# Grouped cross-attention with the keys on the partitions, in a kernel of eight layers on one core

**Profiler page.** One profiled execution on the slowest core, in us unless ns is written; L12 is line 12 of the kernel. 1 busy time (PEld: TensorE's weight loads), 2 busy tenths in 40 slices (PEclk: granted clock), 3 DMA queues, 4 the chain that ended last, 5 costly groups with the idle time before them and its releaser, 6 DMA issues. The chain is left out here.

```text
span 4412.2 us, 80365 instructions
## 1 busy us (share of the span) xinstructions
PE 3868.0 (88%) x30658; PEld 3396.8 (77%) x30658; DVE 2553.0 (58%) x6045; ACT 2113.2 (48%) x3596; POOL 1380.6 (31%) x1001
## 2 busy tenths in 40 slices
PE   7989538997899899699999958599999999999977
PEld 5777428886777799587787744499999999999976
DVE  6877664454666544466666657455555555555546
ACT  5877513332444344377777734244444444444433
POOL 2333103332000033111111104455555555555532
PEclk9999759998999999799999979799999999999988
DMA  4333106551000043332424214321111111111102
GB/s 128 107 104 113 43 27 180 169 134 39 1 1 1 24 133 97 126 103 97 145 97 143 80 58 137 81 66 44 43 39 61 49 43 38 52 49 47 43 1 76
DMA packets 184533, 333.11 MB, mean 75 GB/s; under 512 B 77148, under 2 KB 153628, under 8 KB 171020
## 3 DMA queue, kind: packets, MB, share of 16 engines
q1 hardware_dynamic: 184156, 327.99, 23.6%
HBM read 260.83 MB, written 67.13 MB: 74 GB/s over the span
## 5 line engine op out<-in xcount | busy, mean ns | idle before, releaser
L703 DVE CUSTOM_DVE_ANT_0 xh_soft<-xh_s,xh_mask 128x500 f32<-128x500 f32 x768 | 487.0, 675 | 143.7 <-PE xh_s L615 138.0
L625 PEld LDWEIGHTS xh_t<-tables,xh_soft 128*125 128x125 f32 x3072 | 372.1, 192 | 83.4 <-issue 40.3
L625 PE MATMUL xh_t<-tables,xh_soft 128*125 128x128 f32 x3072 | 413.5, 287 | 25.5 <-ACT xh_probsT L875 16.8
L868 ACT ACTIVATE xh_soft<-xh_soft,xh_neg_max 128x1500 f32<-128x1500 f32 x256 | 393.6, 1541 | 23.4 <-DVE xh_neg_max L711 23.4
L1351 DVE CUSTOM_DVE_ANT_0 xg_soft<-xg_s,xgw_mask 128x500 f32<-128x500 f32 x384 | 247.3, 677 | 271.3 <-PE xg_s L1261 270.0
L875 ACT ACTIVATE xh_probsT<-xh_t 125x512 f32<-125x512 f32 x640 | 339.1, 598 | 100.1 <-PE xh_t L625 100.0
L1399 ACT ACTIVATE xg_soft<-xg_soft,xg_neg_max 128x1500 f32<-128x1500 f32 x128 | 198.2, 1548 | 374.2 <-DVE xg_neg_max L1355 374.2
L902 POOL TENSOR_TENSOR xh_ctx_low<-xh_ctxT,xh_ctx_high 128x1000 fp32r<-128x1000 f32 x90 | 209.9, 2346 | 452.4 <-ACT xh_ctx_high L855 448.8
L1439 POOL TENSOR_TENSOR xg_soft<-xg_soft,xg_recip 128x1500 f32<-128x1500 f32 x128 | 344.0, 2688 | 10.0
L1285 PE MATMUL xg_o<-xg_probsT,xg_values 125*128 125x224 f32 x1536 | 303.0, 354 | 6.4 <-ACT xg_probsT L1406 5.4
L1285 PEld LDWEIGHTS xg_o<-xg_probsT,xg_values 125*128 125x128 f32 x1536 | 287.4, 191 | 7.3 <-ACT xg_probsT L1406 5.8
(11 more groups left out here) (518 smaller groups left out, 10570.8 us busy)
## 6 DMA issues: line engine op xcount, KB each, us to landing
xh_ctxT<-ctxT SPq DMA_DIRECT2D x32, 1500.0 KB, 8.6
xh_values<-ctx SPq DMA_DIRECT2D x16, 1500.0 KB
x_ctxT<-ctxT SPq DMA_DIRECT2D x16, 1500.0 KB, 22.2
x_ctx_rows<-ctx SPq DMA_DIRECT2D x16, 1500.0 KB
ctx_parts<-xh_ctx_high SPq DMA_DIRECT2D x16, 1500.0 KB, 11.0
ctx_parts<-xh_ctx_low SPq DMA_DIRECT2D x16, 1500.0 KB, 14.3
xgw_ctx_high<-ctx_parts SPq DMA_DIRECT2D x45, 500.0 KB, 3.9
xgw_ctx_low<-ctx_parts SPq DMA_DIRECT2D x45, 500.0 KB, 4.7
```

The lines of the kernel that those rows point to most:

```text
L625: mm = pe.transpose(bank[0:KC, i * 128:(i + 1) * 128], soft[m % 8][:, n * KC:(n + 1) * KC], ident)
L703: v.tensor_tensor_reduce(soft[m % 8][:, j * THIRD:(j + 1) * THIRD], bank[:, 0:THIRD], add, 1.0, -3.0e38, ALU.add, ALU.max, tops[g % 2][:, ...
L868: a.activation(soft[m % 8][:, :], soft[m % 8][:, :], ACT.Exp, bias=neg_max[:, m % RING:m % RING + 1], accum_out=sums[:, m % RING:m % RING ...
```

**Timings so far.**

| what | value |
|---|---|
| time, median of 3 runs | 4404.53 us (4403.17 to 4413.43) |
| profiled execution, its own time | 4413.98 us |
| its span | 4412.2 us |
| busy over the span | PE 88%, PEld 77%, DVE 58%, ACT 48%, POOL 31% |
| mean granted TensorE clock | 0.94 |
| first K matmul and last S matmul of the grouped stage | 2796.0 and 4251.4 us |
| ScalarE: key columns to the high part, 500 wide | 682 ns |
| ScalarE: square of 512 columns | 632 ns |
| ScalarE: exponential of 1500 columns | 1541 ns |
| GpSimd: product of 1500 columns | 2688 ns |

**Reference program.**

```python
q = (hidden_states @ Wq + bq).reshape(b, s, NH, HD).transpose(0, 2, 1, 3)
k = (encoder_hidden_states @ Wk + bk).reshape(b, se, NKV, HD).transpose(0, 2, 1, 3)
v = (encoder_hidden_states @ Wv + bv).reshape(b, se, NKV, HD).transpose(0, 2, 1, 3)
k = jnp.repeat(k, GROUPS, axis=1)
v = jnp.repeat(v, GROUPS, axis=1)
q = _rmsnorm(q, qn_w)
k = _rmsnorm(k, kn_w)
scores = jnp.einsum('bhsd,bhed->bhse', q, k) * scale
scores = scores + attention_mask[:, None, :, :]
probs = jax.nn.softmax(scores.astype(jnp.float32), axis=-1).astype(q.dtype)
out = jnp.einsum('bhse,bhed->bhsd', probs, v)
out = out.transpose(0, 2, 1, 3).reshape(b, s, NH * HD)
return out @ Wo
```

**Change tried.** Scores are computed with 125 keys on the partitions and 4 heads x 56 queries along the row (12 chunks, `soft` 125 x 12 x 224), so the transposes T are gone, and W takes `soft` as it stands. Keys are made transposed, with `wk` stationary and 500 columns moving, so KT is gone; the key norm is a scalar of the row in VectorE's step on the scores, and `kn_w` goes into the queries. Sums of squares over 128 partitions come from matmuls with ones (N), copied and transposed (NT). VectorE takes the maximum over the 12 chunks; two transposes (MT), a maximum, a diagonal matrix and a matmul with ones (BC) spread the negative maximum over the partitions, and VectorE adds it. GpSimd adds the 12 chunks of the exponential to one, a matmul with ones sums it (SM), and VectorE divides the weighed values. ScalarE alone copies V, and there is one group of 4 heads at a time (m = 4 b + g). The mask is transposed once in `grouped_queries`; stored queries lose their padding.

The diff, cut to the plan, the matmuls and the vector work (the code of T, KT, KS and of the row softmax, shown above, is deleted):

```diff
-                v.tensor_scalar(qn_w[:, :], core.column("x3_qn"), float(np.float32(1 / np.sqrt(128))), None,
-                                ALU.mult).then_inc(s["made"], 1)
+                v.tensor_scalar(qn_w[:, :], core.column("x3_qn"), float(np.float32(1 / np.sqrt(128))), core.column("x3_kn"),
+                                ALU.mult, ALU.mult).then_inc(s["made"], 1)
...
 def grouped_plan():
+    plan = [("V", (0, 0, j, c)) for j in range(3) for c in range(2)]
+        plan += [("K", (0, j, g)) for g in range(4)] + [("N", (0, j)), ("NT", (0, j))]
+    for b in range(B):
+        n = 4 * b
+        plan += [("S", n)] + [("W", n - 1), ("SM", n - 1)] * (b > 0) + [("MT", n)] + values(b, 1, 0, 0) + [("BC", n)]
+        plan += values(b, 1, 0, 1) + [("E", (n, 0))] + values(b, 1, 1, 0) + [("E", (n, 1))] + values(b, 1, 1, 1)
+        n += 1
+        plan += [("S", n), ("W", n - 1), ("MT", n)] + values(b, 1, 2, 0) + [("BC", n)] + values(b, 1, 2, 1) + [("E", (n, 0)), ("E", (n, 1))]
+        plan += [("Y", b // 2 - 1)] * (b > 0 and b % 2 == 0) + [("SM", n - 1)]
+        n += 1
+        plan += [("S", n), ("W", n - 1), ("MT", n)] + values(b + 1, 0, 0, 0) + [("BC", n)] + values(b + 1, 0, 0, 1) + [("E", (n, 0))]
+        plan += values(b + 1, 0, 1, 0) + [("E", (n, 1))] + values(b + 1, 0, 1, 1)
+        plan += [("SM", n - 1)]
+        n += 1
+        turn, shift, first, second = [("MT", n)], [("BC", n)], [("E", (n, 0))], [("E", (n, 1))]
+        if b + 1 < B:
+            k = [keys(b + 1, j, g) for j in range(3) for g in range(4)]
+            plan += [("S", n)] + k[0] + k[1] + k[2] + turn + k[3] + shift + k[4] + first + [("N", (b + 1, 0))] + k[5] + second
+            plan += [("NT", (b + 1, 0))] + k[6] + k[7] + k[8] + [("N", (b + 1, 1))] + k[9] + [("NT", (b + 1, 1))] + k[10] + k[11]
+            plan += [("N", (b + 1, 2)), ("W", n - 1), ("SM", n - 1), ("NT", (b + 1, 2))]
+            plan += values(b + 1, 0, 2, 0) + values(b + 1, 0, 2, 1)
+        else:
+            plan += [("S", n), ("W", n - 1)] + turn + shift + [("SM", n - 1)] + first + second + [("W", n), ("SM", n), ("Y", PAIRS - 1)]
+    return plan
...
+                def make_keys(b, j, g):
...
+                    bank, filled = sb.take(pe, ("k", b, j, g))
+                    at, cols = slice(j * THIRD, (j + 1) * THIRD), slice(g * 128, (g + 1) * 128)
+                    pairs = [pair for k in range(2) for pair in split_parts(
+                        parts["wk"][0][:, k, cols], parts["wk"][1][:, k, cols], ctx_high[:, k, at], ctx_low[:, k, at])]
+                    for k, (lhsT, rhs) in enumerate(pairs):
+                        mm = pe.matmul(bank[:, 0:THIRD], lhsT, rhs, start=(k == 0), stop=(k == len(pairs) - 1))
+                    mm.then_inc(filled, 1)
+
+                def square_sums(b, j):
...
+                    for g in range(4):
+                        mm = pe.matmul(bank[32 * g:32 * g + 32, 0:THIRD], ones[:, 0:32], squares[g][:, :], start=True, stop=True)
+                    mm.then_inc(filled, 1)
+                def turn_sums(b, j):
...
+                    for c in range(4):
+                        mm = pe.transpose(bank[0:KC, c * 128:(c + 1) * 128], square_sum[:, c * KC:(c + 1) * KC], ident)
+                    mm.then_inc(filled, 1)
...
                 def scores(m):
...
+                    q_high, q_low = (x[:, 4 * g:4 * g + 4, :].rearrange("p h q -> p (h q)") for x in (queries_high, queries_low))
+                    for i in range(HALF):
+                        bank, filled = sb.take(pe, ("s", m, i))
                         for d in range(2):
+                            cols = slice((2 * i + d) * KC, (2 * i + d + 1) * KC)
+                            for n, (lhsT, rhs) in enumerate(split_parts(keys_high[:, g, cols], keys_low[:, g, cols], q_high, q_low)):
+                                mm = pe.matmul(bank[0:KC, d * GROUP:(d + 1) * GROUP], lhsT, rhs, start=(n == 0), stop=(n == 2))
...
+                def turn_tops(m):
+                    pe.wait_ge(s["maxed"], m + 1)
+                    bank, filled = tb.take(pe, ("MT", m))
+                    for i in range(2):
+                        mm = pe.transpose(bank[0:2 * SQ, i * KC:(i + 1) * KC], tops[:, i * 2 * SQ:(i + 1) * 2 * SQ], ident[0:KC, 0:KC])
+                    mm.then_inc(filled, 1)
+                def spread_tops(m):
+                    pe.wait_ge(s["diag_ready"], m + 1)
+                    bank, filled = tb.take(pe, ("BC", m))
+                    pe.matmul(bank[0:KC, 0:GROUP], ones[0:2 * SQ, 0:KC], diag[:, :, :].rearrange("p i q -> p (i q)"),
+                              start=True, stop=True).then_inc(filled, 1)
+                def weigh(m):
+                    b, g = m // 4, m % 4
+                    pe.wait_ge(s["exp_done"], 2 * m + 2)
+                    if g % 2 == 0:
+                        sb.copied(pe, ("v", b, g // 2, 2, 1))
+                    bank, _ = ob.take(pe, m)
+                        mm = pe.matmul(bank[:, 0:GROUP], values[:, k, g * 128:(g + 1) * 128], soft[m % 2][:, k, :],
+                                       start=(k == 0), stop=(k == NKC - 1))
+                def total(m):
+                    pe.wait_ge(s["sum_ready"], m + 1)
+                    bank, filled = tb.take(pe, ("SM", m))
+                    pe.matmul(bank[:, 0:GROUP], ones[0:KC, :], added[:, 0, :], start=True, stop=True).then_inc(filled, 1)
...
+                        v.wait_ge(s["squared"], 4 * third_number(b, j) + g + 1)
+                        bank, copied = sb.get(v, ("k", *at))
+                        cols = slice(j * THIRD, (j + 1) * THIRD)
+                        v.scalar_tensor_tensor(out=keys_low[:, g, cols], in0=bank[:, 0:THIRD], scalar=bk_col[:, g:g + 1],
+                                               in1=whole(keys_high[:, g, cols]), op0=ALU.add, op1=ALU.subtract).then_inc(copied, 1)
...
+                        sums = bank[0:KC, :].rearrange("p (c g r) -> p c g r", c=4, g=4)[:, :, :, 0]
+                        v.tensor_scalar(var[:, :, :], sums, 1.0 / 128, 1e-6, ALU.mult, ALU.add).then_inc(copied, 1)
...
+                        for i in range(HALF):
+                            bank, copied = sb.get(v, ("s", m, i))
+                            for d in range(2):
+                                c = 2 * i + d
+                                if g == 0 and c % 4 == 0:
+                                    v.wait_ge(s["rstd_ready"], third_number(b, c // 4) + 1)
+                                done = v.scalar_tensor_tensor(
+                                    out=soft[m % 2][:, c, :].rearrange("p (h q) -> p h q", h=4),
+                                    in0=bank[0:KC, d * GROUP:(d + 1) * GROUP].rearrange("p (h q) -> p h q", h=4),
+                                    scalar=rstd[b % 2][:, c, g:g + 1], in1=again(maskT[:, c, :], 4), op0=ALU.mult, op1=ALU.add)
+                                done.then_inc(copied if d else s["masked"], 1)
+                        v.wait_ge(s["masked"], HALF * (m + 1))
+                        for i in range(HALF):
+                            sb.copied(v, ("s", m, i))
+                        v.tensor_reduce(tops[:, :], soft[m % 2][:, :, :].rearrange("p k q -> p q k"), AX.X, ALU.max).then_inc(s["maxed"], 1)
+                    elif op == "MT":
+                        bank, copied = tb.get(v, (op, at))
+                        v.tensor_reduce(neg_max[:, :], bank[0:2 * SQ, 0:2 * KC].rearrange("p (i k) -> p i k", i=2), AX.X, ALU.max,
+                                        negate=True).then_inc(copied, 1)
+                        tb.copied(v, (op, at))
+                        v.tensor_tensor(diag[:, :, :], again(ident[0:2 * SQ, 0:2 * SQ], 2), spread(neg_max[:, :], 2 * SQ),
+                                        ALU.mult).then_inc(s["diag_ready"], 1)
+                    elif op == "BC":
+                        bank, copied = tb.get(v, (op, at))
+                        for i in range(2):
+                            part = soft[at % 2][:, i * HALF:(i + 1) * HALF, :]
+                            v.tensor_tensor(part, part, again(bank[0:KC, 0:GROUP], HALF), ALU.add).then_inc(copied if i else s["shifted"], 1)
+                    elif op == "SM":
+                        bank, copied = tb.get(v, (op, at))
+                        v.reciprocal(recip[:, :], bank[:, 0:GROUP]).then_inc(copied, 1)
+                        tb.copied(v, (op, at))
+                        v.wait_ge(s["weighed"], at + 1)
+                        if at:
+                            v.wait_ge(s["out_done"], at)
+                        v.tensor_tensor(attended[:, :], ob.tiles[0][:, 0:GROUP], recip[:, :], ALU.mult).then_inc(ob.copied_sems[0], 1)
...
+                        bank, _ = sb.get(a, ("k", *at))
+                        n = third_number(b, j)
+                        a.activation(keys_high[:, g, j * THIRD:(j + 1) * THIRD], bank[:, 0:THIRD], ACT.Identity,
+                                     bias=bk_col[:, g:g + 1]).then_inc(s["keys_high"], 1)
```

(219 more changed lines are left out.)

169 lines of the change are left out of this document (37 added, 132 removed).

**Outcome.** Slower: a run takes 6.1% more time than it did.

The kernel takes 4675.53 us (4669.33 to 4688.13, 4 runs) against 4406.06 us before: 1.0613 times as long (95% interval 1.0587 to 1.0638), 269 us more. The profiled execution has a span of 4667.5 us. From the first matmul of keys or values to the last addition to `x`, the grouped stage took 1482 us before (2796.0 to 4277.7) and 1753 us after (2780.0 to 4533.0), so all of the difference lies there. (The two profiled executions as a whole differ by 255 us, since the stage began 16 us earlier in the one after.)

The account below looks back on a forecast made before the run. TensorE was taken to bound the grouped stage, at about 90 us a batch; 2.5 us won times 16 batches is 40 us, less about 10 for the last batch, giving 4375 us, between 4290 and 4470.

Parts of the forecast that it names:

- 1 to 3 us of new waits a batch: Grouped stage: new TensorE waits from the longer chain in each group, leaving 0 to 5 us won in most batches.
- its rival: Strips don't overlap and every group waits for VectorE's maximum and shift: 4 us a batch net, 4470 us; slower had 0.30.
- the maximum over 2688 elements: VectorE's maximum in each group's chain, entered as 2.9 us in the sum of about 13.5 us.
- the whole chain of a group, 13.5 us: VectorE's score steps, maximum, MT, BC and additions: 4.4 + 2.9 + 1.5 + 3 us, with latencies some 13.5, covered barely.
- 3 to 10 us a batch off TensorE: Grouped stage: matmuls and transposes removed, less those added, save TensorE 3 to 10 us of about 90 a batch.
- The forecast's price for a transpose: TensorE: twelve transposes take 1.42 us, priced at 0.11 each; 144 lost a batch make about 16 us.
- Waits at the keys: Fourth group: ScalarE needs 1.3 us a column block against TensorE's 1.37, plus the exponentials.
- 10 us a batch or 3: Twelve f32 ones-products of 500 columns: 10 us in a row, or about 3 us if their four column strips overlap.

**Why the prediction was wrong.**

**The main cause: an order between engines that was not followed through.** The forecast was 4375 us, a small gain, on 1 to 3 us of new waits a batch; the trace has 335 us of waits in TensorE where there were 22.5, some 21 us a batch more, and the kernel took 4675.53 us. The largest was in no term of the sum, nor in its rival. GpSimd's additions for the fourth group waited for a ones-product at the end of that group, since all groups shared one buffer for the sums; the key norms of the next batch, behind them in GpSimd's queue, came late; VectorE and then TensorE stood still, TensorE for 9.6 us in each of 15 batches, 144 us. With a second buffer for the sums alone the kernel took 4513.24 us, 162 us less. GpSimd was looked at as an engine with little to do, which it is (24% busy over the span), not as a queue that something else waits in.

**The second cause: a term mis-sized.** The sum had 2.9 us for the maximum over 2688 elements, an estimate for which it named no row of a reduction. It took 4.80 us, as the elements compared lie 896 bytes apart; read in rows, the same reduction took 2.95 us, and the kernel 4557.77 us (one run). With four elementwise steps in its place, and nothing else changed, the kernel took 4581.31 us, 94 us less. With both repairs, second buffer and elementwise maximum, it took 4414.96 us: the two causes are 261 of the 269 us. The Trainium skill (Advanced Engine Details and Errata, SBUF Cachelines) says that SBUF, the on-chip memory, has lines of 16 bytes and that accesses each on a different line pay a penalty; the 2.95 and 4.80 us agree. The reciprocal of the sums, 1.55 us a group on VectorE, was not priced at all; no run took it away.

**The chain was compared with the wrong cover.** The forecast set the whole chain of a group, 13.5 us, against 12 to 15 us of TensorE's work. In the changed kernel the chain from VectorE's first step on the scores to its last addition took 16.2 us (3504.21 to 3520.37), and with both repairs 13.2 us in the like group of another batch (3590.88 to 3604.03), close to the forecast. Yet MT, the transposes of the maxima, still waits 0.8 us there, because only the scores and the weighing of the group before, 9.3 us of TensorE's work (3588.60 to 3597.91), stand ahead of it, and the maximum ends 10.1 us after the scores began. This is read from the trace; no run moved MT.

**A wait costs more than its length.** After the wait of 9.6 us the granted clock was 0.50, the level of 1.2 GHz, until about 3575 us, some 4.7 us after the wait's end; the windows view of the changed kernel shows both levels:

```profile
3571.00:3575.00 4.00, 4.00 (x21) 4.00 (x20) 2.68 (x5) 1.01 (x2) 3.33 (x2) 0.50 0.00 0
3575.50:3579.50 4.00, 4.00 (x39) 4.00 (x38) 2.70 (x8) 0.60 (x1) 1.24 (x1) 1.00 0.00 0
```

At 1.2 GHz a values matmul starts every 0.213 us, at 2.4 GHz every 0.118; for the 18 at the low level that is 1.7 us a batch. It was so after each of the 15 long waits, and after some of MT's shorter ones as well: after one of 2.29 us at 3513.53 the clock fell, and came back at 3517.

```profile
3513.00:3517.00 4.00, 3.47 (x17) 3.43 (x17) 1.29 (x3) 0.20 (x1) 0.00 (x0) 0.57 0.00 0
3517.00:3521.00 4.00, 4.00 (x35) 4.00 (x34) 3.02 (x2) 2.63 (x5) 0.00 (x0) 1.00 0.00 0
```

The second buffer raised the stage's mean granted clock from 0.93 to 0.96, both repairs to 0.99, and the same 8512 records of matmuls were busy 1382, 1363 and 1322 us: about 60 of the 261 us that both repairs won lie there and not in the waits themselves.

**What held.** That the change takes 3 to 10 us a batch off TensorE: with both repairs PE's busy time in the stage is 1322 us against 1435 before, 7 us a batch less. (The forecast's price for a transpose is a little low: 1.42 us for twelve are 0.118 each, not 0.11, which makes the gain 4 to 11.) That waits would eat most of it held in kind, not in size: with both repairs 146 us of waits are left, about 8 us a batch more than before where 1 to 3 were forecast, and the kernel takes 4414.96 us, 1.0019 (1.0008 to 1.0029) of the one before. So the saving on TensorE is real, and the waits take all of it: 105 us of them for the longer softmax chain on VectorE, 41 us for ScalarE's squares of the keys and its copies of their sums. Waits at the keys were forecast too, from ScalarE's pace of 1.3 us a key block against TensorE's 1.37. The trace shows the tail rather than the pace: the longest, 1.48 us, comes behind the last block, while ScalarE does its two passes of 0.68 us over it, and shortly before ScalarE itself had waited for TensorE (0.30 and 0.45 us).

**What stays open.** Whether the last 146 us could be taken away by another order of the plan, and how much of them the reciprocal causes, was not tried. The trace shows it in one place: in the first group of each batch VectorE does the reciprocal and its product, 1.95 us, between TensorE's MT and the step that takes it up, and the ones-product that spreads the maxima then waits 1.1 us.

**What to carry to other kernels.**

When work moves to an engine with time to spare, follow its queue in program order: what each instruction waits for, where that stands in the others' order, and who waits for what is queued behind it. A buffer that is freed late in a long stage blocks all that is queued behind its next writer; a second buffer was worth 162 us here. Compare a chain of steps with the work that stands ahead of the instruction that waits for it, not with the work of a whole group. Price a reduction by how its elements lie as well as by their number, and a long wait of TensorE with the stretch at the low clock that can follow it.

**What the runs showed of the hardware.**

- Four ones-products with 32 columns of weights each, to four strips of the output (8 records), take 1.04 us together. One after the other they would take about 3.3 us, an estimate from 0.365 us for a plain f32 product of 224 columns. So they run side by side. The Trainium skill (TensorEngine Tiling (Array Packing), Key Properties) says that different tiles can work in parallel; the trace agrees. The forecast had left open 10 us a batch or 3; at three times 1.04 us a batch it is 3.
- A reciprocal of 224 f32 columns took 1.55 us on VectorE, a product of 224 columns 0.39.
- VectorE and GpSimd could slow each other where both had two operands in SBUF: in the kernel with the second buffer and the elementwise maximum, GpSimd's addition of 224 columns took 0.68 us beside VectorE's steps on the scores, which read one operand from PSUM, where TensorE writes, and 2.07 us while VectorE took maxima. VectorE's maximum of 224 columns took 0.73 us beside an addition in place of 0.39, but one of 1344 columns was not slowed (1.56 us). With the reduction, which has one operand, the same additions beside it took 0.67 us (second buffer alone, at 3547.41). This is read from where the instructions overlap; no run set it apart.

```profile
3501.17 2.07 POOL L1487 TENSOR_TENSOR xg_added<-xg_added 125x224 f32<-125x224 f32 x1
...
3517.37 0.68 POOL L1487 TENSOR_TENSOR xg_added<-xg_added 125x224 f32<-125x224 f32 x1
```

```profile
3503.99 0.73 DVE L1393 TENSOR_TENSOR xg_larger<-xg_larger 125x224 f32<-125x224 f32 x1
...
3521.13 0.39 DVE L1393 TENSOR_TENSOR xg_larger<-xg_larger 125x224 f32<-125x224 f32 x1
```
